# Wide attention: next pair's projections behind the first tile of scores, their evictions behind the first exponential

## The diff under test

TensorE's list: the q and k projections of the next pair move from behind the third transpose to behind the first two score tiles, except in the last pair of a batch, where they stay. ScalarE's list: their two evictions move from behind the fourth exponential to behind the first, with the same exception. VectorE's list is unchanged.

```diff
@@ t_batch (TensorE)
             end = p == self.PAIRS - 1
             back = not (first and p == 0)
             self.t_scores(pe, b, p, 0)
+            if not end:
+                self.t_qk(pe, *self.after_unit(b, p), self.use(b, p, "qk"))
             if back:
                 self.t_transpose(pe, *self.before_unit(b, p), 0)
             self.t_scores(pe, b, p, 1)
             if back:
                 for kt in range(1, NK2):
                     self.t_transpose(pe, *self.before_unit(b, p), kt)
-            if not (end and last):
+            if end and not last:
                 self.t_qk(pe, *self.after_unit(b, p), self.use(b, p, "qk"))
             if back:
                 self.t_mix(pe, *self.before_unit(b, p))
@@ s_batch (ScalarE)
                 if back and n == 3:
                     self.s_probs(act, *self.before_unit(b, p), 2)
                 self.s_exp(act, b, p, n)
+                if n == 0 and not end:
+                    self.s_qk(act, p + 1, self.use(b, p, "qk"))
                 if back and n < 2:
                     self.s_probs(act, *self.before_unit(b, p), n)
-            if not (end and last):
-                self.s_qk(act, (p + 1) % self.PAIRS, self.use(b, p, "qk"))
+            if end and not last:
+                self.s_qk(act, 0, self.use(b, p, "qk"))
             if back:
                 self.s_mix(act, *self.before_unit(b, p))
```

## What the kernel has to compute

```python
def _L2_xattn_ref(queries, keys, values, wq_w, wq_b, wk_w, wk_b, wv_w, wv_b, mk, mv, wo_w, wo_b):
    q = (queries @ wq_w + wq_b).reshape(B, S, H, DK).transpose(0, 2, 1, 3)
    k_proj = keys @ wk_w + wk_b
    v_proj = values @ wv_w + wv_b
    k_ext = jnp.concatenate([k_proj, jnp.broadcast_to(mk, (B, MEM, H * DK))], axis=1)
    v_ext = jnp.concatenate([v_proj, jnp.broadcast_to(mv, (B, MEM, H * DV))], axis=1)
    ...
    scores = jnp.einsum('bhsd,bhtd->bhst', q, k) / jnp.sqrt(jnp.float32(DK))
    attn = jax.nn.softmax(scores, axis=-1)
    out = jnp.einsum('bhst,bhtd->bhsd', attn, v)
    ...
    return out @ wo_w + wo_b
x = x + jnp.tanh(g_xattn[2]) * _L2_xattn_ref(_layernorm(x, axis=-1), ctx_1024, ctx_1024, ...)
```

## Baseline

| | before |
|---|---|
| time, median of 3 | 1745.01 us |
| profiled execution, its own time | 1739.11 us |
| span of the profiled execution | 1737.3 us |
| mean granted TensorE clock | 0.909 of full speed |
| first and last exponential of the layer start | 492.7 and 970.9 us |
| TensorE busy, 610 to 670 us | 55.29 of 60 us |
| ScalarE busy, the same stretch | 37.77 of 60 us |
| VectorE busy, the same stretch | 32.39 of 60 us |

### Profiler output for the unedited kernel

How to read it: one execution, slowest core, us unless ns; L and a number is a source line. 1 busy time by engine, 2 the same in 40 slices (tenths; PEclk the granted TensorE clock), 3 DMA queues, 4 the chain that set the end, 5 groups by cost and what they waited for, 6 DMA issues and landing times.

```text
span 1737.3 us, 29999 instructions
## 1 busy us (share of the span) xinstructions
PE 1377.3 (79%) x9690; PEld 1017.3 (59%) x9690; DVE 834.0 (48%) x2160; ACT 701.7 (40%) x1711; POOL 363.8 (21%) x389
## 2 busy tenths in 40 slices
PE   1559859999789999999999759769999379995880
PEld 0449726665466666666666559636666146664770
DVE  5452245663544555555455442255554345536542
ACT  0014315455246666665675314324444125451110
POOL 1335433410100000000000035432310100001646
PEclk9869969999889999999999869989999679995895
DMA  3325534330200000000011025533321133220552
GB/s 119 91 53 168 153 107 114 108 106 13 88 1 4 4 0 3 3 0 3 3 37 28 25 77 159 139 88 96 87 70 35 39 92 84 80 66 25 145 138 69
DMA packets 107529, 118.14 MB, mean 68 GB/s; under 512 B 17445, under 2 KB 85049, under 8 KB 106793
## 3 DMA queue, kind: packets, MB, share of 16 engines
q1 hardware_dynamic: 81176, 92.51, 18.0%
q0 software_dynamic: 7488, 15.35, 4.2%
q10 hardware_dynamic: 18768, 9.05, 1.8%
HBM read 84.08 MB, written 33.46 MB: 68 GB/s over the span
## 4 chain that ended last, share of the span: by engine, by line
PE 47%; DVE 14%; ACT 14%; issue 13%; DMA 4%; POOL 4%; SPq 2%; DVEq 1%; ACTq 0%; POOLq 0%
ACT shared L2401 7%; PE scores L701 7%; PE probs_ps L713 5%; ACT attn_work L2424 4%; PE probs_ps L1526 3%; PE probs_ps L1529 3%; PE mixed L1542 3%; PE scores L1506 3%; PE scores L1508 3%; PE scores L2234 2%; DVE shared L2347 2%; PE misc L2274 2%; POOL w_up L1117 2%; DVE wide_neg_max L2336 2%; PE misc L2220 2%
## 5 line engine op out<-in xcount | busy, mean ns | idle before, releaser
L1747 DVE TENSOR_REDUCE attn_neg_max<-scores 128x4 f32<-128x1024 f32 (+1 forms) x192 | 214.8, 1132 | 180.8 <-PE scores L1508 121.7
L1877 ACT ACTIVATE shared<-probs_ps 128x512 f32<-128x512 f32 (+1 forms) x384 | 195.9, 562 | 146.9 <-PE probs_ps L1529 144.2
L2401 ACT ACTIVATE shared<-scores,wide_neg_max 128x384 f32<-128x384 f32 x256 | 151.8, 593 | 162.2 <-DVE wide_neg_max L2336 125.3
L1529 PE MATMUL probs_ps<-attn_q,attn_k_own 128*128 128x256 f32 (+1 forms) x768 | 193.4, 362 | 0.0
L231 POOL TENSOR_SCALAR ln_var<-ln_mv 128x2 f32<-128x2 f32 (+2 forms) x41 | 9.4, 229 | 822.6 <-DVE ln_mv L223 800.6
L1100 POOL DMA_INDIRECT w_up<-moe_table_x,table_lists x138 | 132.3, 959 | 147.5 <-issue 69.6
L2336 DVE TENSOR_REDUCE wide_neg_max<-scores 128x1 f32<-128x384 f32 x256 | 130.6, 552 | 51.0 <-PE scores L2237 50.2
L1529 PEld LDWEIGHTS probs_ps<-attn_q,attn_k_own 128*128 128x128 f32 x768 | 144.5, 195 | 11.9
L701 PE MATMUL scores<-xnt_stage,w_up 128*128 128x256 f32 x552 | 136.6, 392 | 3.3 <-DVE xnt_stage L916 2.1
L1508 PE MATMUL scores<-attn_k_own,attn_q 128*128 128x512 f32 x256 | 135.5, 597 | 0.0
L1035 ACT ACTIVATE shared<-scores,xnt 128x256 f32<-128x256 f32 x184 | 72.4, 473 | 120.3 <-PE scores L701 120.2
(11 more groups left out here) (274 smaller groups left out, 2338.0 us busy)
## 6 DMA issues: line engine op xcount, KB each, us to landing
w_up<-in_l_up SPq DMA_DIRECT2D x69, 256.0 KB, 2.5
attn_q<-attn_rows_q SPq DMA_DIRECT2D x48, 256.0 KB
attn_rows_k<-attn_work SPq DMA_DIRECT2D x96, 96.0 KB, 1.9
attn_k_own<-attn_rows_k SPq DMA_DIRECT2D x192, 48.0 KB
attn_rows_q<-attn_work SPq DMA_DIRECT2D x96, 96.0 KB, 1.9
moe_table_y<-w_up ACTq DMA_DIRECT2D x69, 128.0 KB
w_down<-in_l_down SPq DMA_DIRECT2D x2, 2048.0 KB, 8.4
attn_work<-in_l_mask SPq DMA_DIRECT2D x8, 512.0 KB, 3.7
```

Of the source, the lines that this page charges most:

```text
L1529: ins = nc.tensor.matmul(heads[:, i, seen], self.m.k_own[:, s, g, 2 * pair + i, kt * P:(kt + 1) * P], self.m.q[:, s, g, seen], start=False ...
L1747: nc.vector.tensor_reduce(self.m.neg_max[:, qt, :, g], scores, AX.X, ALU.max, negate=True).then_inc(self.scores_drained.sem, 1)
L1877: nc.scalar.activation(out, scores, ACT.Exp, scale=float(1 / np.sqrt(HD))).then_inc(self.probs_drained.sem, 1)
L2401: nc.scalar.activation(self.probs[:, p % 2, n, :], k.scores[:, n, 0:S + MEM], ACT.Exp, bias=self.neg_max[:, p % 2, n:n + 1], accum_out=sel ...
```

## Timing with the edit

Run time went up by 2.7%.

| | before | changed | ratio, 95% interval |
|---|---|---|---|
| time, median | 1742.39 us (4 runs) | 1790.84 us (4 runs) | 1.0272 [1.0225, 1.0319] |
| span of the profiled execution | 1737.3 us | 1790.5 us | |
| TensorE waits for ScalarE's k eviction ahead of the value projection, 520 to 960 us | 24.2 us | 2.7 us | |
| TensorE busy, 610 to 670 us | 55.29 of 60 us | 53.06 of 60 us | |

The account below looks back on a forecast made before the run. The prediction took a loop across engines, not one engine, to bound the kernel; 28 us for longer units plus 5 us for late transposes, 33 us on 1745, gave 1778 us, range 1762 to 1793.

Parts of the forecast that it names:

- No engine sets the period, a loop across engines does: Where the change acts, units repeat every 6.78 us; TensorE is nearly full, but a cross-engine loop sets that period.
- A second loop: Last exponential through reciprocal, normalisations, value eviction and maximum to first exponential: 6.39 us, with 0.39 us of slack.
- The evictions make a plain unit 0.31 us longer: Between first and last exponential, 0.70 us of q and k evictions makes 7.09 us, 0.31 more; 28 units so.
- Units with layer norm, output or transpose become 0.70 us longer: Where VectorE also does layer norm, or steps transpose x or form the output: whole 0.70 us, about 28 units.
- 5 us in all on these waits: Late projections push the second and third transposes behind the moment ScalarE wants them: 5 us added, an estimate.
- The sum of 33 us for the order of work: Over 56 units changing order: 28 x 0.70 + 28 x 0.31 = 28 us, plus 5 us for late transposes.
- No term for TensorE's clock: The forecast's sum holds only longer units and late transposes; it gives no time to a change of TensorE's clock.
- The strongest way to the other side: ScalarE hides evictions in 1.97 us idle, TensorE regains 0.42 us in most units: about 1724 us; chance of faster 0.07.

## Review

### Why the prediction was right about the direction and the loop, and 13 us short

The prediction was 1778 us, and the changed kernel took 1790.8. Two causes were measured behind the 48 us. The main one is the new order of work, about 31 us. Some 26 of them come from ScalarE's evictions of q and k, which now stand between the first and the last exponential of a unit, on a loop through ScalarE and VectorE that had less slack than they take; some 5 come from the projections' new place. With these evictions alone moved into that stretch and TensorE's order as before, and with the value projection computed twice ahead of the two long waits of TensorE so that its clock kept up, the kernel took 1773.2 us against 1744.8. The other cause, about 14 us in the profile, is TensorE's clock: with the value projection computed twice in the same places, the changed kernel took 1774.5 us (beside a kernel before of 1746.7) instead of 1790.8 (beside 1742.4).

In what follows the interval of a unit is the time from one unit's reciprocal to the next. Plain units are those with no layer norm, output or transpose of x in that interval, and neither the first nor the last pair of a batch.

- **No engine sets the period, a loop across engines does.** Right. The value projection's wait for the evictions went (24.2 to 2.7 us over 440 us of the trace), VectorE's idle time of 0.39 us ahead of the maximum went, and the kernel was slower.
- **A second loop (last exponential, reciprocal, normalise, value eviction, maximum, exponential) takes 6.39 us, 0.39 less than a unit.** Right as a mechanism, and 0.09 us too long: the last pair of a batch keeps its evictions at the end while its value projection need not wait for them, and its interval fell from 6.79 to 6.30 us, so the slack was 0.49 us. The gain of 0.49 us in each batch was left out of the sum.
- **The evictions make a plain unit 0.31 us longer.** Too small for the change, whose plain units grew by 0.51 us, from 6.79 to 7.30. With the projections and the evictions one place later each they grew by 0.24 us; the other 0.27 us were ScalarE's waits for late projections and late second transposes. The prediction had put 5 us in all on these waits, as an estimate. There are 20 plain intervals, and 20 x 0.27 is 5.4 us.
- **Units with layer norm, output or transpose become 0.70 us longer.** Right: the two with layer norm grew by 0.73 and 0.72 us, the one with the output by 0.74, the one with the transpose by 0.72 to 0.74, where TensorE kept its clock. The same 0.74 us was measured for the first pair of a batch, which the prediction had counted as plain: the evictions of the last pair still stand ahead of its value projection, so its loop had no slack either.
- **The sum of 33 us for the order of work.** It cost 31.5 us in the changed kernel's profile (45.8 less 14.3) and 31.8 us in the one with the value projection twice. That the sum comes so close is in part luck. The 28 units with an extra step cost 20.5 us, forecast 19.6. All others were forecast at 13.7 us (28 plain units and the 5 us) and cost 11.0: 20 plain ones 9.7 and the first pairs 5.2, less 3.9 for the last pairs.
- **No term for TensorE's clock.** This is the step that failed. The sum took every duration at the clock of before, which was granted in full through the layer from 550 us on. Ending the value projection earlier without making VectorE ready earlier stretched TensorE's wait for the value eviction from 0.6 to 1.33 us, in front of the output and of the transpose of x. Behind seven of these fourteen waits TensorE ran at half clock for some microseconds, on the path: in front of the output a group of sixteen matmuls took up to 3.8 instead of 2.05 us. The granted clock was 0.50 of full speed from 693.5 to 695.0 us, behind such a wait, and 1.00 from 697.0 to 699.5; the same matmuls took 275 ns each at full clock and at most 582. The Trainium skill, in "TensorE: Matmul & The Clock Gate", section "What's actually happening", says that the array's clock has two levels, 2.4 and 1.2 GHz, set by how busy TensorE has been of late. The trace agrees on the two levels, 1.00 and 0.50.
- **The strongest way to the other side: ScalarE hides the evictions in its 2 us of idle time.** It did not: with the change ScalarE still idles 1.91 us a unit. That idle time lies behind the last exponential, where ScalarE waits for VectorE; work put ahead of the last exponential delays both.

One reading that the study started with fell. It was that the evictions are the whole cost and the projections' new place is harmless. With the projections moved alone the kernel took 1798.7 us against 1746.7, its plain units 7.53 us, as the transposes came late for ScalarE while the evictions still held up the value projection. Either half of the change is enough to lose; done together they overlap, so their costs do not add, and the projections' place adds only the 5 us above to what the evictions cost.

### What to carry to other kernels

Before moving work on an engine out of one wait, list every loop that goes through that engine, with its length, and check on which of them the new place lies; idle time of the engine helps only if it lies behind the new place and ahead of what the next loop needs. The Trainium skill, in "Perfetto Trace Analysis", section "Optimization Strategies", advises, where the matmul engine waits for other engines, to work on those that block the critical path. In this case the path is what counted: a wait of 0.42 us a unit was taken from the matmul engine and the unit became 0.51 us longer, because a second loop was only 0.49 us shorter than the first. And when a change makes TensorE ready earlier than its partner, look at the waits that grow: in this kernel TensorE ran at half its clock behind half of the waits that had grown to 1.33 us.

### What the runs showed that was not expected

- TensorE's clock fell although it was busy for some 53 of 60 us, and the length of the wait ahead of the output and the transpose of x does not decide it alone. With the evictions alone moved these waits were 1.84 us, and the clock fell behind 13 of 14. At 1.33 us it fell behind 7 of 14 in the changed kernel, but behind one with both parts one place later. At 1.40 us (evictions alone, value projection twice) it fell behind one, and at 0.88 us (the changed kernel, value projection twice) behind none. At 0.6 us it fell behind none in the kernel before, but behind four with the projections moved alone, where another wait of 0.64 us came in every plain unit. What else decides was not settled; each count is from one profiled execution.
- Sixteen repeated value projections, useless work on the fullest engine, made the changed kernel about 1% faster (ratio to the kernel before 1.0166 against 1.0272).
